# Edge ranks summed by TensorE, counts from accumulators, a scan in two pieces, and a second-layer update worked through in five chunks

### Which function is being tuned?

```python
h = jnp.maximum(_layernorm(x, axis=-1), 0.0)
x = x + _L0_gnn_ref(h, edge_attr_64, ...)      # edge MLP, sum by dst, node MLP
h = jnp.maximum(_layernorm(x, axis=-1), 0.0)
x = x + _L1_gnn_ref(h, edge_index, ...)
h = jnp.maximum(_layernorm(x, axis=-1), 0.0)
x = x + _L2_gnn_ref(h, ...)                    # three hops
h = jnp.maximum(_layernorm(x, axis=-1), 0.0)
x = x + _L3_gnn_ref(h, ...)                    # attention by dst
# in _L1_gnn_ref:
out = jax.ops.segment_sum(h[row] * norm[:, None], col, num_segments=n) + b
out = jax.nn.elu(out)
mu = out.mean(axis=0)
var = out.var(axis=0)
out = (out - mu) * jax.lax.rsqrt(var + EPS) * bn_gamma + bn_beta
m = out.mean(axis=-1, keepdims=True)
v = out.var(axis=-1, keepdims=True)
out = (out - m) * jax.lax.rsqrt(v + EPS) * ln_gamma + ln_beta
```

### What does the change do?

In "places" the one-hot is made by compares that also accumulate the counts, and both it and the running counts are laid out by piece. The scan is run per piece, the second one after the first piece's places are out. The masked ranks are no longer reduced by VectorE: TensorE multiplies each window's by the identity and adds them up in a PSUM bank. The passes of the first layernorm go by five windows. In the second layer's edge pass the first accumulator starts from `aux` and not from zero. update1 is written anew in five chunks of five windows, which VectorE, ScalarE, TensorE and the store pass on; several passes become fused operations of one window with an accumulator, and row scaling, squares with their sums, and the last layernorm's rows go to ScalarE.

```diff
+            acc_place = bank(6, P, EJ)
+            PIECES = ((slice(0, FIRST * RING), slice(FIRST * RING, EJ)), (slice(0, EJ),))
+            masked, ranked = sem("masked"), sem("ranked")
+            onehot_all = onehot[:, :, :].rearrange("p w j -> p (w j)")
+            piece = lambda all_, j: all_[:, j.start * NW:j.stop * NW].rearrange("p (w j) -> p w j", w=NW)
...
+                    def add_ranks(n, j):
+
+                        for w in range(NW):
+                            pe.wait_ge(masked, n * NW + w + 1)
+                            last = nc.tensor.matmul(acc_place[:, j], ident[:, :], piece(cum, j)[:, w, :], start=(w == 0), stop=(w == NW - 1))
+                        last.then_inc(ranked, 1)
...
+                            add_ranks(1, PIECES[0][1])
...
+                        add_ranks(2 * k, PIECES[k][0])
...
-                        for w in range(NW):
-                            last = v.tensor_scalar(onehot[:, w, :], hi_b[:, :], wcol[:, w:w + 1], None, ALU.is_equal)
-                        link(last)
-                        flat = onehot[:, :, :].rearrange("p w j -> p (w j)")
-                        link(v.tensor_tensor_scan(cum[:, :], flat, floor_at.broadcast_to([P, NW * EJ]), 0.0, ALU.add, ALU.max))
-                        ends, count, tiles, tcum, off = (small[:, i, :] for i in range(5))
-                        link(v.tensor_copy(ends, cumw[:, :, EJ - 1]))
-                        link(v.tensor_copy(count[:, 0:1], ends[:, 0:1]))
-                        v.tensor_tensor(count[:, 1:NW], ends[:, 1:NW], ends[:, 0:NW - 1], ALU.subtract).then_inc(counted, 1)
+                        base, count, tiles, tcum, off, before, earlier = (small[:, i, :] for i in range(7))
+                        for n, j in enumerate(PIECES[k]):
+                            for w in range(NW):
+                                last = v.tensor_scalar(piece(onehot_all, j)[:, w, :], hi_b[:, j], wcol[:, w:w + 1], 0.0, ALU.is_equal, ALU.add,
+                                                       accum_out=(earlier if n + 1 < len(PIECES[k]) else count)[:, w:w + 1])
+                        if len(PIECES[k]) > 1:
+                            link(last)
+                            last = v.tensor_tensor(count, count, earlier, ALU.add)
+                        last.then_inc(counted, 1)
+                        dve.wait_ge(counted, k + 1)
+
+                        def scan_piece(j):
+                            link(v.tensor_tensor_scan(cum[:, j.start * NW:j.stop * NW], onehot_all[:, j.start * NW:j.stop * NW],
+                                                      floor_at.broadcast_to([P, (j.stop - j.start) * NW]), 0.0, ALU.add, ALU.max))
+
+                        scan_piece(PIECES[k][0])
                         dve.wait_ge(summed, k + 1)
 
                         total = bank(4 + k, P, NW)
@@ -515,15 +535,21 @@
 
                         link(v.tensor_tensor(off, tcum, tiles, ALU.subtract))
                         link(v.tensor_scalar(off, off, float(P), -1.0, ALU.mult, ALU.add))
-                        link(v.tensor_tensor(off, off, bank(2 + k, P, NW), ALU.add))
-                        link(v.tensor_tensor(off, off, ends, ALU.subtract))
-                        link(v.tensor_tensor(off, off, count, ALU.add))
-                        for j in ((slice(0, FIRST * RING), slice(FIRST * RING, EJ)) if k == 0 else (slice(0, EJ),)):
+                        link(v.tensor_tensor(base, off, bank(2 + k, P, NW), ALU.add))
+                        link(v.memset(before[:, 0:1], 0.0))
+                        for n, j in enumerate(PIECES[k]):
+                            if n > 0:
+                                scan_piece(j)
+
+                            link(v.tensor_copy(before[:, 1:NW], piece(cum, j)[:, 0:NW - 1, j.stop - j.start - 1]))
+                            link(v.tensor_tensor(off, base, before, ALU.subtract))
+                            if n > 0:
+                                link(v.tensor_tensor(off, off, earlier, ALU.add))
                             for w in range(NW):
-                                last = v.scalar_tensor_tensor(out=cumw[:, w, j], in0=cumw[:, w, j], scalar=off[:, w:w + 1],
-                                                              in1=onehot[:, w, j], op0=ALU.add, op1=ALU.mult)
-                            link(last)
-                            link(v.tensor_reduce(acc_place[:, j], cumw[:, :, j].rearrange("p w j -> p j w"), AX.X, ALU.add))
+                                at = piece(cum, j)[:, w, :]
+                                last = v.scalar_tensor_tensor(out=at, in0=at, scalar=off[:, w:w + 1], in1=piece(onehot_all, j)[:, w, :],
+                                                              op0=ALU.add, op1=ALU.mult).then_inc(masked, 1)
+                            dve.wait_ge(ranked, k * len(PIECES[0]) + n + 1)
...
-                    x, h_, a_ = X[:, :, :], H[:, :, :], aux[:, :, :]
+                    x, h_ = X[:, :, :], H[:, :, :]
+                    fives = [slice(w, w + 5) for w in range(0, NW, 5)]
                     link(v.tensor_reduce(mean, x, AX.X, ALU.add))
                     link(v.tensor_scalar(mean, mean, 1.0 / D, None, ALU.mult))
-                    link(v.tensor_tensor(a_, x, over_windows(mean), ALU.subtract))
-                    link(v.tensor_tensor(h_, a_, a_, ALU.mult))
+                    for f in fives:
+                        last = v.tensor_tensor(aux[:, f, :], X[:, f, :], over_windows(mean)[:, f, :], ALU.subtract)
+                    link(last)
+                    for f in fives:
+                        last = v.tensor_tensor(H[:, f, :], aux[:, f, :], aux[:, f, :], ALU.mult)
+                    link(last)
                     link(v.tensor_reduce(var, h_, AX.X, ALU.add))
                     v.tensor_scalar(var, var, 1.0 / D, 1e-5, ALU.mult, ALU.add).then_inc(centred, 1)
                     dve.wait_ge(rooted, 1)
                     link(v.reciprocal(rstd, std))
-                    v.scalar_tensor_tensor(out=h_, in0=a_, scalar=0.0, in1=over_windows(rstd), op0=ALU.max, op1=ALU.mult).then_inc(rows_made, 1)
+                    for f in fives:
+                        last = v.scalar_tensor_tensor(out=H[:, f, :], in0=aux[:, f, :], scalar=0.0, in1=over_windows(rstd)[:, f, :], op0=ALU.max,
+                                                      op1=ALU.mult)
+                    last.then_inc(rows_made, 1)
...
-                            if kind != "attend":
+                            if kind == "mlp":
                                 v.memset(acc[:, :, :], 0.0).then_inc(cleared, 1)
+                            if kind == "gcn":
+
+                                v.tensor_copy(accw[0][:, :, 0:D], aux[:, :, :]).then_inc(cleared, 1)
+                                v.memset(acc[:, 1, :], 0.0).then_inc(cleared, 1)
                             dve.sem_inc(added, 4)
                             if kind != "attend":
-                                dve.wait_ge(cleared, 3 if kind == "mlp" else 2)
+                                dve.wait_ge(cleared, 3)
...
-                    h, a = H[:, :, :], aux[:, :, :]
-
-                    link(v.tensor_tensor(h, accw[0][:, :, 0:D], accw[1][:, :, 0:D], ALU.add))
-                    link(v.tensor_tensor(h, h, a, ALU.add))
-                    link(v.tensor_tensor(h, h, over_windows(dinv), ALU.mult))
-                    link(v.tensor_tensor(h, h, over_nodes(vecs[:, 0, :]), ALU.add))
-                    v.tensor_scalar(a, h, 0.0, None, ALU.min).then_inc(elu_in, 1)
-                    dve.wait_ge(elu_out, 1)
-                    link(v.scalar_tensor_tensor(out=h, in0=h, scalar=0.0, in1=a, op0=ALU.max, op1=ALU.add))
-                    v.tensor_scalar(h, h, -1.0, None, ALU.add).then_inc(col_in, 1)
+
+                    def join(c):
+                        v.tensor_tensor(H[:, fives[c], :], accw[0][:, fives[c], 0:D], accw[1][:, fives[c], 0:D], ALU.add).then_inc(joined, 1)
+
+                    def clip(c):
+                        a = aux[:, fives[c], :]
+                        dve.wait_ge(scaled, c + 1)
+                        link(v.tensor_tensor(a, a, beside(vecs[:, 0, :]), ALU.add))
+                        v.tensor_scalar(H[:, fives[c], :], a, 0.0, None, ALU.min).then_inc(clipped, 1)
+
+                    def make_elu(c):
+                        h = H[:, fives[c], :]
+                        dve.wait_ge(raised, c + 1)
+                        v.scalar_tensor_tensor(out=h, in0=aux[:, fives[c], :], scalar=0.0, in1=h, op0=ALU.max, op1=ALU.add).then_inc(elu_made, 1)
+
+                    v.memset(eps[:, :], 1e-5)
+                    for i in range(L + 2):
+                        if i < L:
+                            join(i)
+                        if 1 <= i <= L:
+                            clip(i - 1)
+                        if i >= 2:
+                            make_elu(i - 2)
 
                     dve.wait_ge(summed, 1)
```

(169 more changed lines are left out.)

### What does the profiler show before the change?

The page is one execution under the profiler, slowest core; times in us unless marked ns, Lnnn a source line. Parts: engine busy times, 40 slices in busy tenths (PEclk is TensorE's granted clock), DMA queues, the critical chain, the costliest instruction groups (busy, mean ns, idle before and its releaser), DMA issues. The chain is left out here.

```text
span 4473.6 us, 126236 instructions
## 1 busy us (share of the span) xinstructions
PE 3355.4 (75%) x30703; PEld 2773.4 (62%) x30748; DVE 3333.3 (75%) x11466; ACT 1308.4 (29%) x6411; POOL 2987.1 (67%) x3315
## 2 busy tenths in 40 slices
PE   0377228888868888549997899969999488887776
PEld 0011116666645555449997899969998277776776
DVE  9999514444467777599997999979998666666666
ACT  0000013444334444222222322223222222222664
POOL 3777767777537777337776677757777277775654
PEclk9999657787765555579998999979999655555788
DMA  6111123333312222311112111121112355555332
GB/s 193 48 50 52 48 72 80 79 81 80 51 41 52 52 52 52 43 36 52 52 52 43 57 52 52 52 49 52 52 52 51 77 153 153 153 153 116 102 96 75
DMA packets 310291, 325.17 MB, mean 73 GB/s; under 512 B 112561, under 2 KB 255074, under 8 KB 310092
## 3 DMA queue, kind: packets, MB, share of 16 engines
q0 software_dynamic: 98496, 203.54, 19.0%
q1 hardware_dynamic: 211721, 120.77, 9.9%
HBM read 252.62 MB, written 71.46 MB: 72 GB/s over the span
## 5 line engine op out<-in xcount | busy, mean ns | idle before, releaser
L887 POOL DMA_INDIRECT hop_gbuf<-table,hop_slot x1122 | 1087.3, 969 | 507.9 <-issue 299.6
L887 POOL DMA_INDIRECT layer_gbuf<-table,layer_slot x880 | 836.8, 951 | 367.7 <-issue 198.0
L1094 PE MATMUL PS<-held,hop_nodes 125*128 125x128 bf16 x14850 | 930.3, 220 | 0.5 <-DVE hop_nodes L1283 0.5
L1094 PEld LDWEIGHTS PS<-held,hop_nodes 125*128 125x128 bf16 x14850 | 882.4, 98 | 10.0 <-DVE hop_nodes L1283 1.7
L1345 DVE TENSOR_TENSOR acc<-PS,acc 125x129 f32 (+3 forms) x2640 | 647.0, 284 | 265.5 <-issue 149.2
L887 POOL DMA_INDIRECT scores_gbuf<-tab_kv,scores_slot x440 | 431.9, 982 | 210.0 <-issue 121.0
L350 POOL DMA_INDIRECT dst_rows<-places_rowbuf,places_placebuf x416 | 438.5, 1054 | 192.1 <-issue 129.4
L975 ACT COPY hop_lt<-PS 96x256 bf16<-96x256 bf16 x660 | 243.4, 369 | 1034.5 <-PE PS L1111 991.2
L1169 PE MATMUL PS<-hop_hm,hop_S 128*125 128x129 f32 x2640 | 450.1, 294 | 68.2 <-DVE acc L1345 61.1
L1169 PE MATMUL PS<-layer_hm,layer_S 128*125 128x130 f32 (+1 forms) x1760 | 439.3, 394 | 65.8 <-DVE acc L1345 40.7
L1283 DVE TENSOR_SCALAR hop_nodes<-lines,node_id 125x384 bf16 (+1 forms) x1650 | 460.3, 331 | 11.7 <-PE PS L1094 5.9
(11 more groups left out here) (371 smaller groups left out, 6364.9 us busy)
## 6 DMA issues: line engine op xcount, KB each, us to landing
edge_v<-scores_gbuf SPq DMA_DIRECT2D x220, 128.0 KB, 2.6
attend_gbuf<-edge_v SPq DMA_DIRECT2D x220, 128.0 KB
hop_gbuf<-table,hop_slot POOLq DMA_INDIRECT x1122
dst_rows<-places_zeros SPq DMA_DIRECT2D x1, 14960.0 KB
layer_rows<-dst_rows SPq DMA_DIRECT2D x220, 68.0 KB
layer_gbuf<-table,layer_slot POOLq DMA_INDIRECT x880
places_rowbuf<-in_edge_attr_dram SPq DMA_DIRECT2D x51, 256.0 KB
scores_gbuf<-tab_kv,scores_slot POOLq DMA_INDIRECT x440
```

The source lines that it names most:

```text
L887: pool.indirect_dma_start(out=gbuf[:, p, k, :], out_offset=None, in_=table, in_offset=bass.IndirectOffsetOnAxis(ap=slot[:, p, k:k + 1], ax ...
L1094: last = nc.tensor.matmul(local_at[:, b * P:(b + 1) * P], nodes[:, p, i, b * P:(b + 1) * P], held3[:, w0 + i, c, :], start=False, stop=(w0 ...
```

### What were the times without the change?

| what | before |
|---|---|
| profiled execution | 4475.32 us, span 4473.6 us |
| busy PE / DVE / ACT / POOL | 3355.4 / 3333.3 / 1308.4 / 2987.1 us |
| granted TensorE clock, mean | 0.775 |
| 0 to 60 us: PE / DVE / POOL busy, DMA | 1.02 / 52.43 / 2.40 us, 308 GB/s |
| DMA in slices of 3 us, 9 to 51 us | 349 to 354 GB/s, then 301, 244, 143 |
| transfer that zeroes `dst_rows` | 14960 KB, issued at 5.7 us |
| indirect writes in "places" | 416, from 64.4 to 632.8 us |
| VectorE's last operation in "places" | starts at 525.57 us, 0.89 us for two |
| update1: idle of VectorE for the two column sums | 7.7 and 8.7 us |
| accumulating compare, 128x128 f32, in the edge pass | 0.34 us, 0.08 us to read the accumulator |

### What was predicted before the run?

VectorE was taken to bound both places: its ranking before GpSimd's first write, and its serial chain in the second layer's update. 4477.4 us less 9 and 31 gave 4437 us, range 4424 to 4453.

### Faster or slower?

Faster: a run takes 0.82% less time than it did.

The changed kernel takes 4439.02 us (median of four runs, 4438.42 to 4445.26) against 4477.03 us for the kernel before (median of four too): 38.0 us less, a ratio of 0.9918 with a 95% interval of 0.9907 to 0.9929. The forecast was 4437 us.

A forecast was written before the change was run, and what follows sets the result against it.

The forecast's parts named there:

- 9 in the edge-ranking stage: Places stage: VectorE's ranking ahead of GpSimd's first indirect write gets shorter, net about 10 us, taken as 9 us.
- 31 in the second layer's update: Second layer's update, 109.6 us of almost all serial VectorE passes: 15, 6 and 10 us saved in its three parts.
- The part up to the subtraction of the mean: Update's first part: join, clip and ELU in chunks plus a 4 us tail, in place of 32.2 us; 15 saved.
- the 13 us that the sum gave VectorE here: Update's first part: join, clip and ELU in chunks cost VectorE about 13 us, beside 12 on ACT.
- The centring: Update's centring and squares: PE's 8 us sum is overlapped, 10 us in place of 16; 6 saved.
- From the root to the end: Update from ACT's root on, 61.3 us before: chunks 38.5 us, tail 6, 3.5 us addition, root part, end; 10 saved.
- the estimated 7.7 us of VectorE and 7.3 of ScalarE: Update from the root to the end: estimated work of each engine per chunk, 38.5 us for the chunks.
- the layernorm in fives: First layernorm in the places stage: the reductions saved by its passes in fives are off the path, so no gain counted.
- 18.5 and 2.8 us saved against 12 and 0.5 us of new cost: Ahead of the first write: scan 18.5 us and reduction 2.83 saved; compares 18 in place of 6.03, last matmul half a microsecond.
- The rank sum on TensorE: Places stage, ahead of the first write: only the last matmul counted, half a microsecond, against a 2.83 us reduction taken out.
- The accumulating compares: Places stage, ahead of the first write: estimated 18 us in place of 6.03, from 0.34 us of a 128-wide one.

### Why was the prediction right, and where its steps were off?

The forecast was 40 us off the 4477 us, 9 in the edge-ranking stage and 31 in the second layer's update. Measured were 38.0 us (4439.02 against 4477.03). In the two profiled executions these stages are 9.2 and 28.0 us shorter, 37.2 us together. For the update the mechanism was the one forecast; for the ranking stage the size came out by luck, as two errors cancelled.

**Main cause.** The second layer's update went from 109.6 to 81.5 us because VectorE, ScalarE and TensorE now work on different chunks at the same time. With the same code in one chunk the stage took 117.8 us and the kernel 4475.8 us, against 4481.9 us for the kernel before on that chip; with the old update put back and all else changed, the kernel took 4471.7 us there, 10.3 us less than before and 4.1 us less than with the new update in one chunk. So the fused operations and the work moved to ScalarE did not make the stage shorter by themselves. The overlap needs them, though: over the stage VectorE was busy 87.6 us before and 66.4 after, ScalarE 18.4 and 56.6. Chunks alone, with VectorE's 87.6 us of work kept, could hardly have brought the stage to 81.5 us; this is an estimate from those busy times, and no such kernel was run.

**The part up to the subtraction of the mean: 15 us were forecast, 9.2 came.** The step that failed is the 13 us that the sum gave VectorE here for all chunks together, with nothing for GpSimd's clearing beside them; VectorE was busy 19.1 us. GpSimd clears 6800 f32 columns in 5.76 us just then, and a tensor_scalar of one f32 operand that starts within it took 5.40 us in place of 0.49. With the clearing put behind the start of the centring, this part took 17.1 us with VectorE busy 14.2, 15.1 us less than before the change, as forecast. The stage took 77.3 us in place of 81.5; the whole kernel, 0.9897 of before in place of 0.9918, can't be told from the change by its interval (0.9881 to 0.9914 against 0.9907 to 0.9929). The Trainium skill, page "SBUF — State Buffer", section "Who interferes with whom", says that tensor_scalar can enter a mode that also takes the pair of ports shared with GpSimd, that whoever issues first keeps the pair for its whole instruction, and that two SBUF inputs collide only with a GpSimd instruction that reads SBUF. The runs agree: the clip that was issued 0.7 us into the 5.76 us of clearing ended 0.4 us behind it, while in the run with the clearing moved it lay beside passes with two inputs, and those kept their length (3.77 us for five, 3.49 us for a whole one).

**The centring, 6 us forecast, 8.2 measured** (16.0 to 7.8 us): As forecast, TensorE's second sum now overlaps with the squares. The 2.2 us on top are luck: the sum had no term for TensorE's clock, and the 50 passes took 5.72 us at a granted clock of 1.00 (2.4 GHz throughout), in place of 8.58 us at 0.66 before, a mean of the two levels. TensorE had been idle for 2.0 us ahead of them in the changed kernel and 7.4 us before. With GpSimd's clearing moved it had been idle for 2.0 us as well, but the passes took 7.39 us at 0.77 and the part 9.5 us, 6.5 less than before; what sets the clock stays open.

**From the root to the end, 10 us forecast, 10.7 measured** (61.3 to 50.7 us). Five chunks at the estimated 7.7 us of VectorE and 7.3 of ScalarE, and the last addition of 3.5 us, make 42.0 and 36.5 us; busy were VectorE 39.9 us and ScalarE 39.4.

**The ranking of the edges: the sum of 9 us was right and its reason was not.** The prediction said that the first indirect write would start about 9 us earlier and the stage move with it, and that the layernorm in fives was off the path. The first write came 4.7 us earlier, 3.6 us of it were left after 18 writes, and the passes in fives gave about 5 more. (The terms of that sum, 18.5 and 2.8 us saved against 12 and 0.5 us of new cost, make 8.8 us and not the "about 10" it names; the 9 us it goes on with fit them.) Two steps failed:

- The rank sum on TensorE was taken at half a microsecond. Fifty f32 passes of 64 columns took 10.93 us, 0.22 us each, behind masks that VectorE makes in 4.98 us, and VectorE waited 6.32 us; each pass loads the identity again, and 54 loads were busy for 11.54 us of the 17 us around them. With VectorE's own reduction of 2.83 us in its place, the first write started at 56.4 in place of 59.7 us and the next stage at 629.2 in place of 632.1 (630.5 to 632.3 in four traces with the rank sum on TensorE), from one execution. The accumulating compares took 17.6 us (21.94 to 39.57) against the 18 forecast, the scan of 1600 columns 3.49.
- VectorE's layernorm was called off the path since it ends 100 us before GpSimd. But its passes over two f32 operands of 3200 columns hold the write that GpSimd is issuing: three writes of 3.52, 3.22 and 3.80 us before, against about 1 us for a free one. The old kernel with the passes in fives alone reached the next stage at 636.8 us in place of 641.3 and took 0.9984 of before; the changed kernel with this layernorm in whole passes reached it at 637.0 in place of 632.1. The Trainium skill, page "SBUF — State Buffer", section "Who interferes with whom", says that a VectorE instruction with two SBUF inputs contends with a GpSimd instruction that reads SBUF and that tensor_reduce never does on this chip. The traces agree, if issuing an indirect write counts as such an instruction, which no run here shows by itself: each of the three held writes ends 0.83 or 0.84 us behind a pass over two inputs, and the reductions of 3.49 us held none. The Trainium skill also reports there that tensor_tensor did not stall a DMA issued by GpSimd; here it did (writes of 3.52 and 3.22 us beside two tensor_tensor passes), and the measurement decides.

What stays open is why the 25 masking operations of the second table, 0.57 us each in a row, still hold one write for 10.94 us, in the kernel before as in the changed one, while layernorm passes of 0.75 us do not, and the two writes just ahead of it beside the same masking took 1.27 and 1.39 us; it was not tried. The changed kernel there:

```profile
146.33 14.15 DVE L550 SCALAR_TENSOR_TENSOR places_cum<-places_cum,places_small,places_onehot 128x416 f32<-128x416 f32 x25
...
150.38 10.94 POOL L354 DMA_INDIRECT dst_rows<-places_rowbuf,places_placebuf  x1 [0.30 <-issue]
```

### What carries over to other kernels?

A chain of whole-tensor passes on one engine is worth cutting into chunks when two engines can share its work, but the gain is the overlap: count each engine's work, take the larger one and a tail, and expect a loss if the pieces run one behind the other. An engine that ends early can still set the pace of GpSimd's DMA, so look at the durations of single indirect writes beside VectorE's passes before calling those passes free. Put a long GpSimd clearing where VectorE has two-operand passes or nothing to do, and price f32 sums on TensorE by the number of passes, not by their columns alone.

### What did the runs show of the hardware that was not expected?

- A 5.76 us GpSimd memset stretched one VectorE tensor_scalar on 125x640 f32 from 0.49 to 5.40 us, while two-input passes beside a moved clearing kept their length.
- Cutting passes of 3.49 us into five of 0.75 us costs VectorE 0.28 us per pass (3.77 us for five) and takes the long indirect writes beside them from 3.2 to 3.8 us down to at most 1.6 us.
- On TensorE an f32 sum through the identity took 0.22 us per pass at 64 columns (10.93 us for 50) and 0.32 us at 352 columns (16.14 us for 50): five and a half times the columns for one and a half times the time. At 64 columns a pass takes hardly longer than its weight load, 0.21 us (11.54 us for 54). Busy times of the changed kernel in the two stretches (PE, PEld, DVE, ACT, POOL, clock, DMA share, GB/s):

```profile
40.00:57.00 17.00, 11.85 (x54) 11.54 (x54) 10.23 (x38) 0.00 (x0) 0.00 (x0) 1.00 1.14 320
81.00:98.00 17.00, 16.80 (x53) 10.24 (x52) 9.11 (x20) 0.85 (x6) 12.80 (x7) 1.00 0.11 30
```

- A compare with an accumulator has a pace of 0.20 us at 64 columns, 0.50 us at 352 and 0.57 us at 416 in bf16; without one, 416 columns took 0.24 us (6.03 us for 25).
- TensorE's 50 passes of the second column sum took 5.72 us at a granted clock of 1.00, 7.39 us at 0.77 and 8.58 us at 0.66, the clock taken while they ran.
